# First FFN's weights unpacked with a subtraction on TensorE, one more half FFN after the attention, and the second FFN's weights loaded in blocks

## The diff under test

The chunks of the first FFN's weights are at most 512 columns wide, 35 in place of 27. VectorE takes the nibbles out in place, ScalarE turns them into float16, and TensorE adds them to minus (zero + 1), which a small selection matrix spreads over the rows, in PSUM; VectorE then multiplies by the scale, ScalarE takes the high part and GpSimd the low one. Six buffers hold the packed words, and loads no longer wait in the scheduler for the load before. Tiles 6 and 7 give their attention output to DRAM and form the eighth half of the FFN, and the ranks of the halves are new: three of them stand behind the attention's last unit. The second FFN's gate and up weights lie in seven blocks, each with its own semaphore.

```diff
-HW = INTER0 // 2
-CH0 = [(k, g, c, HW) for c in (0, HW) for k in "gu" for g in range(KD)] + [("d", g, 0, D) for g in range(NJ)]
...
+LATE = (6, 7)
+HALF = [t for t in range(NT) if t not in LATE] + list(LATE)
...
+W0C = 512
+CH0 = [(k, g, c, min(W0C, INTER0 - c)) for c in range(0, INTER0, W0C) for k in "gu" for g in range(KD)] + [("d", g, 0, D) for g in range(NJ)]
 NC0 = len(CH0)
+NPK = 6
...
+W1N = INTER1 // W1C
+W1_EARLY = 5
...
+FLOWING = ("w0", "w1c", "x_load", "w1_load")
...
-            A("SP", "w0", c, 6500, [("deq", c - 2)] if c >= 2 else [], r - 6)
-            A("DVE", "deq", c, 2600 if n == HW else 1900, [("w0", c)], r)
-            A("POOL", "deq_w", c, 1600 if n == HW else 1230, [("deq", c), ("w0_lo", c - 2) if c >= 2 else None], r)
-            A("ACT", "w0_hi", c, 780 if n == HW else 600, [("deq_w", c)], r)
-            A("POOL", "w0_lo", c, 1600 if n == HW else 1230, [("w0_hi", c)], r)
+            A("SP", "w0", c, 6500, [("deq_c", c - NPK)] if c >= NPK else [], r - 12)
+            A("DVE", "deq", c, 180 + 0.75 * n, [("w0", c)], r)
+            A("ACT", "deq_c", c, 130 + 0.9 * n, [("deq", c), ("wd", c - 2) if c >= 2 else None], r)
+            A("PE", "wd", c, 70 + 0.85 * n, [("deq_c", c)], r, takes=1)
+            A("DVE", "deq_w", c, 150 + 1.05 * n, [("wd", c), ("w0_lo", c - 2) if c >= 2 else None], r, frees=("wd", c))
+            A("ACT", "w0_hi", c, 170 + 0.86 * n, [("deq_w", c)], r)
+            A("POOL", "w0_lo", c, 100 + 2.1 * n, [("w0_hi", c)], r)
...
+        if t in LATE:
+            A("SP", "x1_store", t, 2500, [("x1", t)], r - 4)
...
+            x1 = ("x1", HALF[t])
+            if HALF[t] in LATE:
+                old = NT + LATE.index(HALF[t]) - RING
+                x1 = A("SP", "x1_load", t, 4500, [("x1_store", HALF[t]), ("x2_store", TURN[old])], soon)
+            A("PE", "ftr", t, 440, [x1, ("gu", (h - 1, NJ - 3), 0) if h else None], r0, takes=1)
...
-            A("SP", "w1_load", "g", 30000, [("gu", (NHB - 1, NJ - 1), GU_PIECES - 1), ("w1s", NC1 - 1)], fill)
-            A("SP", "w1_load", "d", 30000, [("w1_load", "g"), ("x2_sum", NT - 1)], fill)
+            for n in range(W1N):
+                A("SP", "w1_load", n, 6500 + 4500 * (n if n < W1_EARLY else n - W1_EARLY),
+                  [("gu", (NHB - 1, NJ - 1), GU_PIECES - 1), ("w1s", NC1 - 1)] if n < W1_EARLY else [("down", NT - 1, DOWN_PIECES - 1)], fill)
+            A("SP", "w1_load", "d", 22000, [("x2_sum", NT - 1)], fill)
...
-START_AT = {"PE": 5100, "ACT": 6400, "DVE": 13100, "POOL": 5100, "SP": 17500}
...
-FFN0_AT = [(40, 100), (100, 140), (140, 185), (190, 235), (235, 270), (270, 330), (400, 420), (420, 440)]
+FFN0_AT = [(32, 100), (107, 150), (150, 215), (200, 266), (266, 339), (437, 442), (404, 412), (412, 432)]
...
-            if c == 0 or k != CH0[c - 1][0]:
-                sp.wait_ge(sem(f"st_zs_{k}"), 16)
-            if c >= 2:
-                sp.wait_ge(sem("deq_z"), c - 1)
+            if c >= NPK:
+                sp.wait_ge(sem("deq_c"), c - NPK + 1)
             src = bcast(A[f"q0{k}"][g * 16:g * 16 + r // PACK, c0:c0 + n], 1, PACK)
-            sp.dma_start(pk[0:r, c % 2, 0:n], src).then_inc(sem(f"ld_pk{c % 2}"), 16)
-            sp.dma_start(zb[0:r, c % 2, 0:n], zs_dram[k][g, c0:c0 + n].partition_broadcast(r)).then_inc(sem(f"ld_pk{c % 2}"), 16)
-            sp.dma_start(w0[k][1][0:r, g, c0:c0 + n], A[f"s0{k}"][g, c0:c0 + n].partition_broadcast(r)).then_inc(sem(f"ld_pk{c % 2}"), 16)
+            sp.dma_start(pk[0:r, c % NPK, 0:n], src).then_inc(sem(f"ld_pk{c % NPK}"), 16)
+            sp.dma_start(w0[k][1][0:r, g, c0:c0 + n], A[f"s0{k}"][g, c0:c0 + n].partition_broadcast(r)).then_inc(sem(f"ld_pk{c % NPK}"), 16)
...
+        def sp_x1_store(sp, t):
+            sp.wait_ge(sem("x1"), t + 1)
+            sp.dma_start(x1_dram[LATE.index(t)], xr[:, t % RING, :]).then_inc(sem(f"st_x2_{t % RING}"), 16)
+        def sp_x1_load(sp, n):
+            at, use = ring_place(n)
+            sp.wait_ge(sem(f"st_x2_{HALF[n] % RING}"), 16 * (HALF[n] // RING + 1))
+            sp.wait_ge(sem(f"st_x2_{at}"), 16 * use)
+            sp.dma_start(xr[:, at, :], x1_dram[LATE.index(HALF[n])]).then_inc(sem(f"ld_xr{at}"), 16)
...
                 if kind == "w1_load":
-                    if key == "g":
+                    if key == 0:
                         sp.wait_ge(sem("st_w1"), 32 * NC1)
                         sp.wait_ge(sem("f0_gu"), NJ * NHB)
+                    if key == W1_EARLY:
+                        sp.wait_ge(sem("f0_down"), NT)
                     if key == "d":
                         sp.wait_ge(sem("x2_sum"), NT)
-                    for k, p in {"g": (("g", 0), ("g", 1), ("u", 0)), "u": (), "d": (("u", 1), ("d", 0), ("d", 1))}[key]:
-                        sp.dma_start(w1[k][p][:, :, :], w1_dram[k][p].rearrange("g p n -> p g n")).then_inc(sem(f"ld_w1{k}"), 16)
+                        for part in (0, 1):
+                            sp.dma_start(w1d[part][:, :, :], w1d_dram[part].rearrange("g p n -> p g n")).then_inc(sem("ld_w1d"), 16)
+                    else:
+                        sp.dma_start(w1gu[:, key, :, :, :], w1gu_dram[key]).then_inc(sem(f"ld_w1_{key}"), 16)
...
-        def pool_dequant(pool, c):
-            k, g, c0, n = CH0[c]
-            r = rows0(k, g)
-            hi, lo = (w0[k][p][0:r, g, c0:c0 + n] for p in (0, 1))
-            pool.wait_ge(sem("deq_z"), c + 1)
-            if c >= 2:
-                pool.wait_ge(sem("w0_lo"), c - 1)
-            pool.tensor_tensor(wv[0:r, c % 2, 0:n], hi, lo, ALU.mult).then_inc(sem("deq_w"), 1)
...
+            if kind == "deq_c":
+                _, _, r, n = rows_cols(c)
+                act.wait_ge(sem("deq_n"), c + 1)
+                if c >= 2:
+                    act.wait_ge(sem("wd"), c - 1)
+                act.activation(nib[0:r, c % 2, 0:n], pk[0:r, c % NPK, 0:n], ACT.Copy).then_inc(sem("deq_c"), 1)
...
         def dve_dequant(dve, c):
+            _, _, r, n = rows_cols(c)
+            dve.wait_ge(sem(f"ld_pk{c % NPK}"), 32 * (c // NPK + 1))
+            q = pk[0:r, c % NPK, 0:n]
+            dve.tensor_scalar(q, q, shift[0:r, 0:1], 15, ALU.logical_shift_right, ALU.bitwise_and).then_inc(sem("deq_n"), 1)
+        def dve_scale(dve, c):
             k, g, c0, n = CH0[c]
             r = rows0(k, g)
-            dve.wait_ge(sem(f"ld_pk{c % 2}"), 48 * (c // 2 + 1))
-            dve.tensor_scalar(nib[0:r, c % 2, 0:n], pk[0:r, c % 2, 0:n], shift[0:r, 0:1], 15, ALU.logical_shift_right,
-                              ALU.bitwise_and).then_inc(sem("deq_n"), 1)
-            dve.wait_ge(sem("deq_n"), c + 1)
-            dve.scalar_tensor_tensor(out=w0[k][0][0:r, g, c0:c0 + n], in0=nib[0:r, c % 2, 0:n], scalar=W_SCALE,
-                                     in1=zb[0:r, c % 2, 0:n], op0=ALU.mult, op1=ALU.subtract).then_inc(sem("deq_z"), 1)
+            dve.wait_ge(sem("wd"), c + 1)
+            if c >= 2:
+                dve.wait_ge(sem("w0_lo"), c - 1)
+            dve.scalar_tensor_tensor(out=wv[0:r, c % 2, 0:n], in0=ps[0:r, JOB_BANK["wd", c], 0:n], scalar=W_SCALE,
+                                     in1=w0[k][1][0:r, g, c0:c0 + n], op0=ALU.mult, op1=ALU.mult).then_inc(sem("deq_w"), 1)
...
+        def pe_dequant(pe, c, bank):
+            k, g, r, n = rows_cols(c)
+            c0 = CH0[c][2]
+            G = KD if k in "gu" else NJ
+            if c == 0:
+                pe.wait_ge(sem("sel"), 1)
+                pe.wait_ge(sem("zs_done"), 3)
+            pe.wait_ge(sem("deq_c"), c + 1)
+            pe.matmul(ps[0:r, bank, 0:n], sel[0:G, g, 0:r], zs["gud".index(k)][0:G, c0:c0 + n], start=True, stop=False)
+            pe.matmul(ps[0:r, bank, 0:n], identh[0:r, 0:r], nib[0:r, c % 2, 0:n], start=False, stop=True).then_inc(sem("wd"), 1)
```

More of the change, by code:

```diff
@@ L144, in v_after, with ring_place @@
     return max([END[x] for x in range(t) if TILE[x][0] == b - 2], default=0)
-HW = INTER0 // 2
-CH0 = [(k, g, c, HW) for c in (0, HW) for k in "gu" for g in range(KD)] + [("d", g, 0, D) for g in range(NJ)]
+LATE = (6, 7)
+HALF = [t for t in range(NT) if t not in LATE] + list(LATE)
+TURN = {t: n for n, t in enumerate(HALF)}
+def ring_place(n):
+    t = HALF[n]
+    t = NT + LATE.index(t) if t in LATE else t
+    return t % RING, t // RING
+W0C = 512
+CH0 = [(k, g, c, min(W0C, INTER0 - c)) for c in range(0, INTER0, W0C) for k in "gu" for g in range(KD)] + [("d", g, 0, D) for g in range(NJ)]
 NC0 = len(CH0)
+NPK = 6
 W1C = 256
+W1N = INTER1 // W1C
+W1_EARLY = 5
 CH1 = [(k, g, c, W1C) for k in "gu" for g in range(KD) for c in range(0, INTER1, W1C)] + \
@@ L202, in add @@
         chain = (engine, chain or kind)
-        after = [a for a in after if a] + ([self.chains[chain]] if chain in self.chains else [])
+        after = [a for a in after if a] + ([self.chains[chain]] if chain in self.chains and kind not in FLOWING else [])
         self.chains[chain] = name
@@ L241, in way_in @@
         A, r = self.add, IN_AT[t]
+        if NI <= t < RING:
```

(118 more changed lines are left out.)

39 lines of the change are left out of this document (19 added, 20 removed).

## The program it belongs to

```python
# first FFN: gate, up 512x1376, down 1376x512; 8 nibbles in an int32 along k
q = qweight[k // PACK, :] >> (k % PACK * 4)[:, None] & 15
z = zeros[:, n // PACK] >> (n % PACK * 4)[None, :] & 15
w = q * s[g] - (z + 1) * s[g]            # g = k // 128
inter = gate * jax.nn.sigmoid(gate) * up
out = (inter @ Wd).astype(jnp.float16)
...
# second FFN: gate, up 512x1792, down 1792x512
w = (imatrix - zeros) * scales            # repeated over groups of 128 rows
...
x = _layernorm(x + attention(x))
x = _layernorm(x + ffn0(x))
x = _layernorm(x + hydra(x))
x = _layernorm(x + ffn1(x))
```

## The kernel as it stood

| | before |
|---|---|
| median of 3 runs | 1572.14 us (1571.1 to 1572.25) |
| the profiled execution | 1570.86 us |
| its span | 1568.8 us |
| TensorE busy | 1437.2 us (92%) |
| VectorE busy | 1087.5 us (69%) |
| ScalarE busy | 805.2 us (51%) |
| GpSimd busy | 703.0 us (45%) |
| chain that ended last | TensorE 68%, VectorE 21%, issue 5%, ScalarE 4% |

### One profiled run, no edit

One profiled execution on the slowest core, in us unless ns is written; L12 is line 12 of the kernel. 1 busy time (PEld: TensorE's weight loads), 2 busy tenths in 40 slices (PEclk: granted clock), 3 DMA queues, 4 the chain that ended last, 5 costly groups with the idle time before them and its releaser, 6 DMA issues.

```text
span 1568.8 us, 33841 instructions
## 1 busy us (share of the span) xinstructions
PE 1437.2 (92%) x12464; PEld 1075.6 (69%) x12464; DVE 1087.5 (69%) x2385; ACT 805.2 (51%) x1723; POOL 703.0 (45%) x886
## 2 busy tenths in 40 slices
PE   6867799999999999999999989279999999989998
PEld 4645587787876787877777856166767776757865
DVE  4888768776766767767878786686786978862111
ACT  2766658776676767666777624233342433412211
POOL 5657565665656565656321233324333443521211
PEclk8868899999999999999999999689999999999999
DMA  6333233433323223332111103600101001000000
GB/s 195 102 112 85 65 77 101 108 79 100 88 76 91 70 75 99 90 92 81 45 52 52 32 14 141 235 1 1 42 1 42 1 14 39 3 8 14 8 14 15
DMA packets 94221, 100.34 MB, mean 64 GB/s; under 512 B 11565, under 2 KB 76672, under 8 KB 94056
## 3 DMA queue, kind: packets, MB, share of 16 engines
q1 hardware_dynamic: 92818, 98.10, 21.7%
q10 hardware_dynamic: 1238, 0.07, 0.1%
HBM read 78.70 MB, written 19.43 MB: 63 GB/s over the span
## 4 chain that ended last, share of the span: by engine, by line
PE 68%; DVE 21%; issue 5%; ACT 4%; POOL 1%; DMA 0%; DVEq 0%; SPq 0%; POOLq 0%; ACTq 0%
PE ps L1539 14%; PE ps L1704 11%; PE ps L1602 9%; PE ps L1554 6%; PE ps L1592 5%; PE ps L1499 4%; PE ps L1526 3%; PE ps L1724 3%; PE ps L1615 3%; DVE xraw L1325 3%; PE ps L1595 2%; PE ps L1502 2%; PE ps L1652 2%; PE ps L1485 2%; PE ps L1517 1%
## 5 line engine op out<-in xcount | busy, mean ns | idle before, releaser
L1160 DVE TENSOR_REDUCE nmax<-ps 128x1 f32<-128x384 f32 (+3 forms) x352 | 219.1, 633 | 76.2 <-PE ps L1595 73.8
L1029 ACT ACTIVATE pth<-ps 128x512 f16<-128x512 f32 (+1 forms) x352 | 196.5, 560 | 138.5 <-PE ps L1602 134.8
L1038 ACT ACTIVATE Pe<-ps,nmax 128x256 f32<-128x256 f32 (+3 forms) x512 | 246.2, 534 | 31.7 <-DVE nmax L1160 31.2
L1155 DVE TENSOR_TENSOR ptl<-ps,pth 128x512 f16<-128x512 f32 (+1 forms) x352 | 217.2, 632 | 33.4 <-ACT pth L1029 31.6
L1602 PE MATMUL ps<-identf,Pe 128*128 128x128 f32 x1280 | 207.2, 282 | 3.8 <-DVE ptl L1155 3.7
L1602 PEld LDWEIGHTS ps<-identf,Pe 128*128 128x128 f32 x1280 | 143.1, 146 | 34.4 <-issue 11.9
L941 POOL TENSOR_TENSOR int1l<-prod,int1h 128x256 f16<-128x256 f32 x112 | 86.5, 776 | 175.2 <-ACT int1h L1118 175.2
L1592 PE MATMUL ps<-kT,qT 128*128 128x256 f16 (+3 forms) x512 | 141.1, 309 | 24.9 <-ACT Pe L1038 24.3
L1704 PE MATMUL ps<-x3h,w1gh 128*128 128x256 f16 x448 | 123.3, 275 | 5.0 <-DVE prod L1395 3.9
L1704 PE MATMUL ps<-x3h,w1gl 128*128 128x256 f16 x448 | 123.3, 275 | 0.0
L1704 PE MATMUL ps<-x3l,w1gh 128*128 128x256 f16 x448 | 123.3, 275 | 0.0
(11 more groups left out here) (236 smaller groups left out, 3952.8 us busy)
## 6 DMA issues: line engine op xcount, KB each, us to landing
xr<-in_x SPq DMA_DIRECT2D x16, 256.0 KB, 5.0
x_dram<-xr SPq DMA_DIRECT2D x16, 256.0 KB, 2.0
x2a<-x_dram SPq DMA_DIRECT2D x4, 1024.0 KB, 5.1
x<-x_dram SPq DMA_DIRECT2D x4, 1024.0 KB, 4.9
out<-x SPq DMA_DIRECT2D x16, 256.0 KB, 2.0
vq<-in_q1g SPq DMA_DIRECT2D x28, 128.0 KB, 2.2
vz<-in_z1g SPq DMA_DIRECT2D x28, 128.0 KB, 3.9
vs<-in_s1g SPq DMA_DIRECT2D x28, 128.0 KB, 4.4
```

Of the source, the lines that this page charges most:

```text
L1029: act.activation(pth[:, u % 3, 0:g * w], ps[:, 2 + u % 2, 0:g * w], ACT.Copy).then_inc(sem("pth"), 1)
L1038: ins = act.activation(Pe[:, u % 2, x * w:(x + 1) * w], ps[:, u % 2, x * w:(x + 1) * w], ACT.Exp, bias=nmax[:, u % 4, x:x + 1])
L1155: dve.tensor_tensor(ptl[:, u % 3, 0:g * w], ps[:, 2 + u % 2, 0:g * w], pth[:, u % 3, 0:g * w], ALU.subtract).then_inc(sem("ptl"), 1)
L1160: dve.tensor_reduce(nmax[:, u % 4, 0:g], ps[:, u % 2, 0:g * w].rearrange("p (g w) -> p g w", g=g), AX, ALU.max, negate=True).then_inc(sem( ...
```

## On the chip

The edit saved 3.8% of the run time.

The changed kernel takes 1512.8 us (1510.6 to 1513.3, 4 runs) against 1572.2 us (1571.1 to 1574.3, 4 runs): a ratio of 0.9618, with a 95% interval of 0.9601 to 0.9635. It is 59 us faster.

The account below looks back on a forecast made before the run. TensorE was taken to bound the kernel's middle, starving before the first FFN's weights are unpacked and behind the attention, where the hydra chain runs on VectorE. Sum: 1572 - 25 + 5 - 30 = 1522 us, between 1497 and 1556.

Parts of the forecast that it names:

- TensorE starves until the weights are unpacked: First 200 us: no gate matmul can run before unpacking ends; filling idle time of 100 to 200 us gains about 25 us.
- The last weight is ready near 110 us, and the first gate matmuls come soon after: First FFN's unpacking: last weight near 110 us, where it was 199.7 us, with first gate matmuls soon after.
- The 70 subtraction matmuls cost TensorE perhaps 10 us, most of it in idle time: First FFN's unpacking: the new subtraction matmuls cost TensorE perhaps 10 us, most of it in idle time.
- What makes the unpacking quick: First FFN's unpacking: loses a VectorE and a GpSimd pass, the zeros' round trip and two-buffer loads; six buffers let loads run ahead.
- A half moved behind the attention ends it 40 to 48 us earlier: TensorE-bound attention: taking out a half FFN of about 48 us ends it 40 to 48 us earlier.
- Behind the attention the half costs some 14 us: Behind the attention: the half meets about 34 us of idle time, adds some 14 us to VectorE and TensorE; 30 remain.
- Unpacking's net worth, 20 us: Start of the kernel: the sum takes off 25 us for filled idle time and adds back 5 us.
- Weights in blocks let the second FFN follow at once: Second FFN's start: it follows the last gates without waiting for all of the load, and keeps its length.
- The way to slower: Weight chunks crossing four engines stall TensorE in the attention, third half delays hydra by 48 us: near 1590 us; slower 0.09.

## Afterwards

### Why the prediction was nearly right

The forecast was 1522 us, between 1497 and 1556; 1512.8 us was measured. The main cause of the gain is that TensorE's idle time fell by 60.3 us, at two places: 30.0 us in the first 200 us and 29.5 us in the stage behind the attention. Each part of the change fills one: with the unpacking alone undone TensorE idled 53.7 us of the first 200 us again, and with the third half alone undone 42.0 us of the stage. With the third half undone the kernel took 1550.4 us, with the unpacking undone 1544.1 us: 37.6 and 31.3 us more than with both. That is more than the 59 us together, since each part is worth more beside the other (below).

- *TensorE starves until the weights are unpacked.* Right. Its idle time in the first 200 us fell from 53.9 to 23.9 us. The forecast of about 25 us between 100 and 200 us was measured as 22.5, and 7.5 us came in the first 100 us.
- *The last weight is ready near 110 us, and the first gate matmuls come soon after.* The first part was right (the last write began at 105.5 us). The second was a step that failed: the gate matmuls began at 145 us. They waited for their own input, which the forecast left out: the first half takes two tiles, and the low part of the second tile's attention output was begun at 143.5 us. Ranked at unit 64 in place of 32 they began at 158.1 us, 13 us behind that input, so at 32 the rank did not hold them. In the kernel before the input was begun at 130.8 us and had to wait for the weights. Why it came 13 us later stays open; with the old unpacking ranked early, and no subtraction on TensorE, it came at 145.0 us. The idle time was filled all the same: from 120 to 140 us, with the first FFN's unpacking over and no gate matmul yet, TensorE was already busy 19.2 of 20 us with the attention alone.
- *The 70 subtraction matmuls cost TensorE perhaps 10 us, most of it in idle time.* This term was too small: they kept TensorE busy for 27.8 us, nearly as much as the 30.0 us of idle time that were filled there. The higher granted clock, of which the forecast had said some would be won back and had put no number on it, offsets most of that: it was 0.91 in place of 0.84 in the first 200 us, and all the other matmuls of the kernel took 21.1 us less in sum. Whether six buffers without TensorE's subtraction would be faster still was not tried.
- *What makes the unpacking quick.* The forecast named lighter passes and loads that run ahead together. With the old passes, the zeros' round trip and two buffers the last low half began at 197.0 us, with two buffers and TensorE's subtraction at 173.3, with six buffers at 105.5. So the loads are the larger step on this path; six buffers with the old passes were not run. Earlier ranks for the old unpacking left it at 196.7 us.
- *A half moved behind the attention ends it 40 to 48 us earlier.* Right: 46.0 us, by the run without the third half.
- *Behind the attention the half costs some 14 us.* This term was too large: 5.6 us by that run. The stage's length follows the hydra's chain, which ends in VectorE's x3l 1.3 us ahead of the second FFN's first matmul before and after. In the chain that ended last, VectorE had 65 us of the stage's 146 and TensorE 57 before, 28 of them gate matmuls of the first FFN; after, VectorE had 90 of 154 and TensorE 33. TensorE's 42 us of idle time in it became 12 us.
- *Unpacking's net worth, 20 us.* Too small with the third half in place: 31.3 us. Without the third half the unpacking and blocks gave 20.9 us, close to the forecast, but by luck: there TensorE's idle time fell by 31.4 us and its busy time rose by 12.0 us, where the forecast had a gain of 25 less 5. Without the new unpacking the third half and blocks gave 27.2 us. Together they give 10 us more than this sum. The attention shows it: moving the half ends it 46.0 us sooner with the new unpacking and 37.1 us with the old. From 200 us to its end TensorE idles 11.5 us in the changed kernel and 18.7 us with the old unpacking; the rest of the difference stays open.
- *Weights in blocks let the second FFN follow at once.* The start was right: 1.3 us after x3l. When the first matmul waited for all weights, the kernel took 1543.5 us, and TensorE stood 20.9 us for the last load. That doesn't measure the blocks against the old load, whose first matmuls did not wait for the down weights: the gate and up blocks had landed 14 us before the wait ended. In the kernel before, the load cost nothing: no DMA was busy after 1015 us, and x3l came at 1033 us.
- *The way to slower.* A chain over four engines that holds up TensorE didn't show: TensorE waited 4.0 us on VectorE's scaling ahead of the subtraction. But 1586.3 us did come, with two buffers, by another way: 734 in place of 582 gate matmuls were left behind the attention. Merely ranking the first half at unit 64 in place of 32 left 733 there and took 1569.2 us, although its attention ended sooner. There 48 of the first FFN's down matmuls, 9 in the changed kernel, were left when the second FFN started. They ran among its gate matmuls, so that the tile that the next hydra step's load needs was normalized at 1051.4 in place of 975.1 us.

The Trainium skill, "DMA: Bandwidth & Descriptors", section "Anatomy of one DMA — SWDGE (gpsimd) path", says that a semaphore wait happens on the sequencer that issues the DMA, before dispatch. The trace agrees for SyncE's queue: with the first half ranked at unit 64, SyncE stood 50.7 us waiting for the first FFN's last matmuls and issued the two block loads behind that wait at 1046.7 us. The same page's section "Rules for kernel authors" advises to issue a load early and wait on its semaphore late; the trace agrees: with loads issued up to six chunks ahead a chunk of weights took 2.5 us, and with two 4.5 us.

### What to carry to other kernels

Look for the stage in which the bounding engine starves, find what chain sets that stage's length, and move work there from a stage that this engine fills; it is nearly free until the chain is reached. Idle time that is filled is a gain only for work that had to be done anyway: here most of what was filled at the start went to the new subtraction. Check what starts when the moved work ends: here it was a weight load, and a wait for all of it cost 30.7 us. In a planned order a small change of rank can cost as much as the whole gain. A long wait in the loading queue need not be the cause: follow the load behind it back to the data that it needs.

### What was not expected of the hardware

With two buffers a chunk of the first FFN's weights (there are 35) took (173.3 - 18.6) / 34 = 4.5 us from one low half to the next, and with six (105.5 - 20.3) / 34 = 2.5 us, for the same operations: with two buffers a load of 256 KB of packed words took 3.1 to 3.6 us in the median to land, and SyncE could issue it only once a buffer was free. The attention alone, once the first FFN's unpacking was over, filled TensorE to 96% from 120 to 140 us at a granted clock of 1.00 (2.4 GHz); from 80 to 100 us, with the unpacking, it was busy for 16.4 of 20 us at 0.90, and in the kernel before, from 100 to 120 us, for 13.1 us at 0.67.
